# Int8 rounding of the rows moved from DVE to ACT and GpSimd, and the last stage taken up half a step later

**Profiler page.** The page is one execution under the profiler, slowest core; times in us unless marked ns, Lnnn a source line. Parts: engine busy times, 40 slices in busy tenths (PEclk is TensorE's granted clock), DMA queues, the critical chain, the costliest instruction groups (busy, mean ns, idle before and its releaser), DMA issues.

```text
span 430.1 us, 12191 instructions
## 1 busy us (share of the span) xinstructions
PE 331.6 (77%) x4044; PEld 238.0 (55%) x4044; DVE 340.1 (79%) x950; ACT 276.7 (64%) x691; POOL 227.9 (53%) x232
## 2 busy tenths in 40 slices
PE   0363399898888988899789888988889998898721
PEld 0232257666555666566557665665556666675510
DVE  1431727897998799988999799889976998999973
ACT  2753347777675668777677777776756666566641
POOL 6004223853575556755577357745764585665332
PEclk9995579999998999999999999999999998999955
DMA  5766674434145624454544625361335213422211
GB/s 183 206 186 192 195 214 127 127 105 148 58 125 172 195 84 127 149 163 139 148 142 117 199 70 170 117 201 54 102 125 167 63 30 105 125 64 67 68 56 51
DMA packets 53551, 55.21 MB, mean 128 GB/s; under 512 B 9896, under 2 KB 44940, under 8 KB 53260
## 3 DMA queue, kind: packets, MB, share of 16 engines
q1 hardware_dynamic: 53488, 54.42, 42.8%
HBM read 36.63 MB, written 8.39 MB: 105 GB/s over the span
## 4 chain that ended last, share of the span: by engine, by line
PE 24%; issue 21%; DVE 19%; POOL 14%; DMA 9%; ACT 3%; SPq 2%; POOLq 1%; DVEq 1%; ACTq 0%
PE qk_ps L1114 8%; DMA x_in<-x 5%; POOL res L401 4%; PE misc L1216 3%; DMA res<-x 3%; DVE c_sb L821 3%; PE u_ps L1140 2%; POOL y L473 2%; PE arg_ps L1094 2%; DVE y L953 2%; POOL res L481 2%; DVE z_scale L968 2%; PE misc L1164 2%; DVE a_m L881 2%; DVE z_round L982 2%
## 5 line engine op out<-in xcount | busy, mean ns | idle before, releaser
L473 POOL TENSOR_TENSOR y<-y,w_head 128x512 f32<-128x512 f32 x32 | 40.9, 1279 | 126.7 <-DVE y L953 126.7
L1114 PE MATMUL qk_ps<-q_blk,kT 128*128 128x256 f32 (+1 forms) x512 | 102.6, 391 | 0.0
L821 DVE TENSOR_TENSOR c_sb<-d_sb,qk_ps 128x512 f32<-128x512 f32 x96 | 65.1, 678 | 15.9 <-issue 8.5
L1114 PEld LDWEIGHTS qk_ps<-q_blk,kT 128*128 128x128 f32 (+1 forms) x512 | 64.6, 165 | 15.7 <-DVE c_sb L821 2.4
L541 ACT ACTIVATE d_sb<-arg_ps 128x512 f32<-128x512 f32 x96 | 56.5, 589 | 10.0 <-PE arg_ps L1094 6.3
L1140 PE MATMUL u_ps<-c_sb,v_row 64*32 64x64 f32 (+1 forms) x2048 | 49.5, 224 | 4.8 <-DVE c_sb L821 4.6
L1075 PE MATMUL misc<-consts,q_row 128*128 128x128 f32 x128 | 23.3, 313 | 30.2 <-ACT q_row L557 19.4
L401 POOL TENSOR_TENSOR res<-res,lin 128x512 f32<-128x512 f32 x32 | 41.2, 1288 | 9.1 <-DVE lin L994 9.1
L481 POOL TENSOR_TENSOR res<-res,y 128x512 f32<-128x512 f32 x32 | 40.7, 1272 | 9.8 <-DMA res<-x 7.9
L1140 PEld LDWEIGHTS u_ps<-c_sb,v_row 64*32 64x32 f32 (+1 forms) x2048 | 34.4, 108 | 18.6 <-DVE c_sb L821 7.3
L982 DVE TENSOR_SCALAR z_round<-z,z_inv 128x256 f32<-128x256 f32 x64 | 42.8, 708 | 1.1 <-issue 0.2
(11 more groups left out here) (114 smaller groups left out, 736.0 us busy)
## 6 DMA issues: line engine op xcount, KB each, us to landing
x_in<-x SPq DMA_DIRECT2D x32, 256.0 KB, 3.5
kT<-ctx_T SPq DMA_DIRECT2D x32, 256.0 KB, 4.1
c_in<-ctx SPq DMA_DIRECT2D x32, 256.0 KB, 4.5
q_blk<-qT SPq DMA_DIRECT2D x128, 64.0 KB, 3.0
res<-x SPq DMA_DIRECT2D x32, 256.0 KB, 3.0
out<-res SPq DMA_DIRECT2D x32, 256.0 KB, 2.2
arg_rhs<-c_rhs SPq DMA_DIRECT2D x2, 912.0 KB
arg_rhs<-parts SPq DMA_DIRECT2D x48, 8.0 KB, 2.2
```

What stands on the lines that cost most here:

```text
L473: pool.tensor_tensor(y_rows, y_rows, w_head[:, :].unsqueeze(1).to_broadcast([P, T, E]), ALU.mult).then_inc(y_weighted, 1)
L821: dve.tensor_tensor(c_sb[:, i], d_sb[:, i], qk_ps[(b.n + i) % 2][:, :, :], ALU.mult)\
L1114: return pe.matmul(bank[keys, heads], kT[:, b.n % KSLOTS, n, t, keys], q_blk[:, b.n % BLOCKS, :, c:c + HALF], start=True, stop=True)
```

**Old kernel.**

- time, median of 3 (lowest to highest): 428.51 us (428.41 to 430.41)
- the profiled execution's own time, and its span: 431.89 us, 430.1 us
- busy: PE, PE weight loads: 331.6 us (77%), 238.0 us (55%)
- busy: DVE, ACT, GpSimd (POOL): 340.1 us (79%), 276.7 us (64%), 227.9 us (53%)
- mean granted clock of PE: 0.934 of full speed
- chain that ended last, by engine: PE 24%, issue 21%, DVE 19%, POOL 14%, DMA 9%, ACT 3%
- one 128x512 operation on POOL (`y` times `w_head`): 1.28 us
- one 128x256 `z` or `q_row` on ACT: 0.59 us

**Task.**

```python
x = x + jnp.tanh(g_xattn[0]) * _L0_xattn_ref(_layernorm(x), ctx_1024, ctx_1024, ...)
x = x + jnp.tanh(g_ffn[0]) * _L0_ffn_ref(_layernorm(x), L0_ffn_rhs)

def _L0_ffn_ref(lhs, rhs):          # the part that the change touches
    lhs_scale = _absmax_scale(lhs, (2,))      # max(|row|, 1e-12) / 127
    rhs_scale = _absmax_scale(rhs, (0,))
    q_lhs = jnp.clip(jnp.round(lhs / lhs_scale), -127, 127).astype(jnp.int8)
    q_rhs = jnp.clip(jnp.round(rhs / rhs_scale), -127, 127).astype(jnp.int8)
    acc = jax.lax.dot_general(q_lhs, q_rhs, (((2,), (0,)), ((), ())), preferred_element_type=jnp.int32)
    return acc.astype(jnp.float32) * lhs_scale * rhs_scale
```

**Patch.** ACT now scales and rounds the rows (`round_rows`), GpSimd converts them (`int8_rows`). On PE the transposes `z_columns` go behind two groups of scores, and `linear` goes to the next step, behind the first scores. ACT's copy `keep_z_qT` goes to the end of its step. DVE's `linear` goes to the start of the next step, behind `x_stats`, which itself moves behind the scale and its inverse. The store is issued behind the residual load and the exponent operands. One step is added at the end.

```diff
-AHEAD, BEHIND = 10, 3
+AHEAD, BEHIND = 10, 4
 # sync
-                store(k + -3)
                 load_residual(k)
                 exponent_operands(k + 2)
+                store(k + -3)
 # gpsimd
+            def int8_rows(b):
+                if b.exists():
+                    pool.wait_ge(z_round_done, b.count())
+                    wait(pool, z_qT_made, b + -1)
+                    pool.tensor_scalar(z_q[:, :, :], z_round[:, :, :], 1.0, -MAGIC, ALU.mult, ALU.add)\
+                        .then_inc(z_q_done, 1)
                 decayed_q(k + 2)
                 decayed_k(k + 2)
+                int8_rows(k + -2)
 # scalar
-            def int8_rows(b):
-                if b.exists():
-                    act.wait_ge(z_round_done, b.count())
-                    wait(act, z_qT_made, b + -1)
-                    act.activation(z_q[:, :, :].rearrange("p t e -> p (t e)"),
-                                   z_round[:, :, :].rearrange("p t e -> p (t e)"), ACT.Copy, bias=-MAGIC)\
-                       .then_inc(z_q_done, 1)
+            def round_rows(b):
+                if b.exists():
+                    act.wait_ge(z_inv_done, b.count())
+                    wait(act, z_q_done, b + -1)
+                    for t in range(T):
+                        last = act.activation(z_round[:, t], z[:, t], ACT.Copy, bias=MAGIC, scale=z_inv[:, t:t + 1])
+                    last.then_inc(z_round_done, 1)
-                int8_rows(k + -3)
+                round_rows(k + -3)
                 squares(k + -1)
                 exponentials(k, LOW)
                 keep_gates(k + 4)
-                keep_z_qT(k + -3)
...
                 head_gain(k + -1)
+                keep_z_qT(k + -3)
 # vector
-            def round_rows(b):
-                if b.exists():
-                    dve.wait_ge(z_inv_done, b.count())
-                    wait(dve, z_q_done, b + -1)
-                    for t in range(T):
-                        last = dve.tensor_scalar(z_round[:, t], z[:, t], z_inv[:, t:t + 1], MAGIC,
-                                                 ALU.mult, ALU.add)
-                    last.then_inc(z_round_done, 1)
                 z_absmax(k + -3)
-                x_stats(k + 10)
                 z_scale_of(k + -3)
                 z_inverse(k + -3)
+                x_stats(k + 10)
+                linear(k + -4)
                 negative_a(k + 3)
-                round_rows(k + -3)
...
                 gate_rest(k + 4)
-                linear(k + -3)
 # tensor
                 scores(k, HIGH1)
                 columns_q(k + 9)
+                linear(k + -3)
                 weighted_values(k)
                 cumulative(k + 4)
...
                 exponent(k + 1, LOW)
-                z_columns(k + -2)
                 scores(k + 1, LOW)
                 exponent(k + 1, HIGH0)
                 scores(k + 1, HIGH0)
-                linear(k + -2)
+                z_columns(k + -2)
                 decay_columns(k + 3)
                 exponent(k + 1, HIGH1)
```

**Forecast.** The loop between PE and DVE binds, DVE's queue making PE wait. Per group 2.9 + 0.5 + about 0.5, less 2.7 to 3.3, gains roughly 0.7 us; times 8, 6 us, giving 422.5 us, range 410 to 436.

**After the run.** The changed kernel takes 417.4 us (median of 4 runs, 414.46 to 423.19) against 429.46 us for the kernel before in the same comparison (4 runs, 428.41 to 432.65). The profiled executions have spans of 430.1 and 412.1 us; that of the changed kernel was the fastest of its four.

What follows compares the result with a forecast made beforehand.

Steps and rivals of the forecast that it cites:

- The transposes' wait: PE's wait before transposing the rounded rows; moving them behind two score blocks was to save 0.7 us per batch, 2.9 per group.
- The relief of DVE: Two roundings leave DVE, 1.3 us per batch; its shorter queue was to gain about 0.5 us per group.
- The end: The end of the kernel, run half a step later; claimed to cost little because the pipeline drains there by its own chain.
- The wait for the product bank: PE's cumulative sums and gate products wait for DVE's emptying: 4.7 us new waiting per group, perhaps 2 absorbed, net 2.7 to 3.3.
- The store behind the residual load: The store no longer holds back the residual load and exponent operands; claimed to gain perhaps 0.5 us per group.

**Why the prediction was right, and where it was wrong.**

The forecast was 422.5 us in a range of 410 to 436; measured were 417.4 us against 429.46 before, ratio 0.9685. Direction and range held. The gain was twice the forecast 6 us. In this part a group is four batches, the middle is the stretch from batch 7 to batch 23, and a group at full clock is added up from the median steps of the middle in which PE's granted clock did not fall.

**Main cause.** The gain comes mainly from moving PE's transposes of the rounded rows behind two blocks of scores. PE executes in order, so in the kernel before each wait in front of the transposes also held the scores: 18.9 us in 26 batches, 13.2 of them for the converted rows, and none afterwards. With the transposes alone put back in front of the scores, all else of the change kept, the kernel takes 437.1 us (ratio 1.0194) instead of 417.4. With the new order alone, rounding still on DVE and conversion on ACT, it takes 421.2 us (ratio 0.9809); with the split of the rounding alone it takes 434.4 us (1.0109). So the split, which looks like the point of the change, is a loss without the new order and a further gain of about one per cent with it.

**The transposes' wait, forecast at 2.9 us per group of four batches.** Right: with them back in front a group at full clock takes 46.6 us instead of 43.8, a difference of 2.8 us, and the steps at either end lose as well (6.4 and 6.7 us).

**The relief of DVE, forecast at 0.5 us per group.** Right in size for the middle: a group at full clock takes 44.4 us with the rounding on DVE and 43.8 with it moved away. The whole middle of the profiled executions seems to say the opposite (177.1 and 180.3 us), because the changed kernel spent 17.1 us of it at half clock and the other none.

**The end, forecast to cost little.** This is the step that failed. The part on the time before took the engines for mostly idle in the last 40 us; DVE was busy for 72% of the time there (28.7 us from 390 to 430). The last eight steps and the end gained 11.2 us of the 18.0 between the profiled executions, 9.7 of them only with the split. There the two roundings of a batch, 0.62 us undisturbed, took 1.8 to 2.5 us on DVE in most batches while GpSimd was at work, as these rows of the kernel before show (timeline, start and duration first):

```profile
403.19 1.27 POOL L473 TENSOR_TENSOR y<-y,w_head 128x512 f32<-128x512 f32 x1 [5.85 <-DVE y L953]
...
404.54 1.27 POOL L481 TENSOR_TENSOR res<-res,y 128x512 f32<-128x512 f32 x1
404.73 2.49 DVE L982 TENSOR_SCALAR z_round<-z,z_inv 128x256 f32<-128x256 f32 x2
...
405.77 1.31 POOL L401 TENSOR_TENSOR res<-res,lin 128x512 f32<-128x512 f32 x1
...
421.52 0.62 DVE L982 TENSOR_SCALAR z_round<-z,z_inv 128x256 f32<-128x256 f32 x2
```

The first pair runs beside two operations of GpSimd and takes 2.49 us; the last, with GpSimd idle, takes 0.62. On ACT the same work took 0.9 us, always. The last steps fell from 9.1 us or more to 8.0. Taking the roundings off DVE is not enough for that: with the split alone they take 9.4 us, and with the whole change but the transposes in front 9.0; with the new order alone they take 9.1. Both parts together are needed. Behind the last copy the split alone gives the gain (25.8 to 22.6 us).

**The wait for the product bank, forecast at 4.7 us per group, with 2 absorbed by other waits.** Mis-sized. The waits were 9.5 / 6 = 1.6 us in front of the cumulative sums and 6.7 / 5 = 1.3 us in front of the gate products, 2.9 us per group. In front of the sums the emptying ended 2.4 us behind DVE's last product and not 3.4, since the scale took 0.17 us there and not 0.9. In front of the gate products it ended 3.5 us behind, as forecast, but PE came to the wait 2.2 us behind that product and not 1.6. With DVE's emptying moved directly behind its last product the waits fell to 0.4 us in all and the kernel to 402.5 us, some 14 us lower; a group at full clock fell from 43.8 to 41.7 us. So the net cost was some 2.1 us per group, where 2.7 to 3.3 had been put in: the wait was taken too long and the absorbed part too large, and the two errors partly cancel.

**PE's clock, for which the forecast had nothing.** At full clock the change takes a group of the middle from 45.2 to 43.8 us, 1.4 us where 0.7 had been forecast. The profiled execution of the changed kernel gave most of that back, 0.8 us being left over the whole middle, in four stretches at half clock. Three of them came behind a wait of 1.7 us for the product bank. That the bank waits cost the clock is suggested by the kernel with the early emptying, which had one stretch of 3.4 us, and is not shown: other waits as long had no such stretch behind them.

**The store behind the residual load, forecast at 0.5 us per group, 4 us in all.** Right in kind and undersized: with the store put back alone the kernel takes 424.7 us, 7 us more, and GpSimd waits 21.4 us for residual rows instead of hardly any. The loss is mostly in the last eight steps; a group at full clock lost only 0.3 us. It may be that the split makes the place worth more, since GpSimd's queue now holds the conversion, which PE needs, behind the residual add, which needs that load; the store's place was not tried without the split.

Open: which of the two parts of the store's move (residual rows or exponent operands) carries its 7 us, and what the order alone gains from the transposes, from the store and from the product half a step later; none was run by itself. That GpSimd is what stretches the roundings on DVE rests on the overlaps in the traces, not on an experiment that took GpSimd's work away. The steps at full clock are those of one execution of each kernel.

**What to carry to other kernels.**

On an engine that runs in order, look first at what stands behind a wait: here the new order alone gained 2%, while taking 1.3 us per batch off the busiest engine without it lost 1%. When work goes to another engine, its result comes at that engine's place in the queue and after that queue's waits, so look whether a consumer in front of critical work has to move with it. When a stage slides to another step, list every buffer that it shares and see whether the stage that frees the buffer can come first; one line of order was worth some 14 us here. Before two executions are compared stage by stage, look at the granted clock in each stage: here it hid most of the gain in the middle.

**What the runs showed of the hardware.**

- DVE operations on SBUF data take several times their time beside GpSimd. The rounding of 128x256 took 0.339 us at least and 1.461 at most in the kernel before; in the kernel after the 128x2 scale took 0.17 to 1.28 and the 128x4 shift, with two inputs in SBUF, 0.14 to 2.26. The operation that writes `lin`, with the product rows in PSUM and one tensor in SBUF, did not stretch: 0.465 to 0.485 us in all 64 cases. One shift of the kernel after, beside what GpSimd ran back to back meanwhile:

```profile
212.00 2.08 DVE L803 SCALAR_TENSOR_TENSOR shift<-mv,rstd 128x4 f32<-128x4 f32 x1
```

```profile
211.94 1.01 POOL L470 TENSOR_TENSOR v_row<-c_in 128x496 f32<-128x496 f32 x1
...
212.91 1.15 POOL L460 TENSOR_TENSOR parts<-rest,parts 32x512 bf16<-32x512 f32 x1
```

  The shift ends with the second of them, at 214.08. This agrees with the Trainium skill, "SBUF — State Buffer", section "Who interferes with whom": DVE and GpSimd share a port pair as an exclusive lock, taken by DVE's two-port modes and, against a GpSimd operation that reads SBUF, by its operations with two inputs in SBUF. Here the shift was held through both operations of GpSimd.
- A stride of two elements at the destination changed neither the rounding's least time (347 ns against 339) nor its stretch (median 702 against 701). By the Trainium skill, "VectorE: DVE Perf Modes", section "What auto-detection actually checks", the two-port mode for a single source asks for both sides in SBUF and for matching or even outermost dimensions, and not for a unit step; the run agrees with it.
- The time by which DVE's operations on SBUF data are stretched mostly vanished with the roundings, and in part it moved. Above the least time of each kind, DVE spent 23.6 us on the roundings in the kernel before, 14.1 on the scale, 13.4 on the head variance and 4.2 on the shifts, 55 us in all. In the kernel after the last three took 13.1, 8.4 and 13.3, 35 us in all. The shifts' rise does not come from the split alone, with which they had 4.3 us.
- ACT's scale-and-add with a constant bias took 0.497 us for 128x256, the same shape with a bias per partition 0.595.
- The granted clock stood at half speed, the level of 1.2 GHz, in four stretches of the middle of the kernel after: from 194.1 to 201.0 us, and for 3.4 us each from 241.9, 286.3 and 303.4 us. Each began within 1.8 us of the end of a stretch of 1.35 to 1.7 us in which PE was idle. Idle stretches as long at 104, 137, 149, 181, 227 and 272 us had nothing of the kind behind them, nor had one of 1.85 us (at 283 us) with the new order alone, so the length of the idle stretch alone does not decide it. Around 197 us the eight products into `ub_ps` took 1.97 us instead of 1.17.
